# Logits from paired rows of q, k and their squares, projections a step ahead, and a new order of stages, in a transformer kernel on one core

## The chip, the cores and the metric

The kernel runs on one core of one Trainium2 chip. The metric is the device time of one execution in microseconds (us), the median over runs. TensorE (PE) multiplies matrices, VectorE (DVE), ScalarE (ACT) and GpSimd (POOL) work elementwise, SyncE (SP) starts the transfers (DMA). Each engine takes its instructions in the order written; engines wait for each other by semaphores.

## What is computed

All of it is float32. `x` has 8 x 1024 tokens of 128 numbers. The result is `x` plus two branches that both read its layer norm:

```python
xn = layernorm(x)
out = xn                                   # branch 1: 6 layers
for l in range(6):                         # 16 heads of 8
    q, k, v = out @ Wq + bq, out @ Wk + bk, out @ Wv + bv
    # per head: u = (q * s) @ omega, nrm = |q * s|^2 / 2
    Q, K = exp(+-u - nrm) / 4              # 16 features a head, for q and for k
    a = causal linear attention(Q, K, v)   # chunks of 128, running sum of K^T v
    h1 = layernorm(out + a @ Wo + bo) * g1 + be1
    out = layernorm(h1 + relu(h1 @ W1 + bf1) @ W2 + bf2) * g2 + be2
e = int8_round(xn / scale) @ weight_q * scale * weight_scale + bias   # branch 2
result = x + out + e
```

## The kernel before

The tokens are cut into NB = 16 blocks of T = 512. A unit is one block in one layer, U = 96 in all. One loop, written for each engine by hand, goes over steps i = -2 to 97, and in each step five units are at different stages: `pre` = i+2 (first 16 only: layer norm of x, its transposition), `f` = i+1 (q, k, v, logits, features), `a` = i (scores, attention, running state), `b` = i-1 (Wo, first layer norm, hidden layer), `c` = i-2 (feed-down, second layer norm, z2 transposed into `x_dim` for the next layer). Branch 2 takes one block in every five steps (`quant(k)`, six stages): its load of `xe` is `quant(0)`.

The logits (`logits`, L307 to L328) multiply q and k (`qk`) by a table of omega (`om`) and add the squares (`sq`) times a constant table: in each half eight products 32x64 with 256 columns from `qk`, then eight from `sq` into the same places. Half of q's and half of k's features lie in one PSUM bank, which is why the host permutes the columns of Wq and Wk. ScalarE makes `qk` and `sq` (`operands`), then `feat` by Exp (`features`).

`attend` (L381) adds cross products (features times running state) and products of masked scores `pw` with the values `vbd`. `Step.wide` (L176) chooses how many of its eight cross-product groups are 64 wide, two products each, and how many 32 wide, four each.

PSUM: X, four banks, holds logits and scores in turn; B, one bank, holds `keys_values` (K^T v) and `attend` in turn; three banks G go round among all other products. `ring` (L195) lists their tenants in the order of TensorE; a product waits until the tenant three places before it is freed (`freed`, L189; `bank`, L286).

The orders around the change. TensorE (L465 on): scores 0, Wo, q, k, scores 1, K^T v, feed-down 0, v, logits, feed-down 1, attend 0, transpositions of z1 and of the keys, hidden 0 and 1, attend 1, hidden 2 and 3, z2, x, attention transposed. VectorE (L729 on): masks 0, `add_rest` (L677) and statistics of t1, masks 1, `add_states` (L649 eight additions, L654 the state spread out), `normalise` z1 (L625), statistics of x, `add_hidden`, `store_values` (L693: v plus bias into `vbd`), `divide` 0, statistics of t2, `normalise` z2, `divide` 1, then branch 2. GpSimd (L809 on): `vep`, `rstd` (L789, L791) for z1, `hs` (L816), `h1` (L820), then `vep`, `rstd` and z0 of a block of x (L795), then `vep`, `rstd` of z2, `xs`, `x_tok`. SP: loads of x and of a layer's weights (L228 to L235), `xe`, stores.

## Time and profile before

| what | value |
|---|---|
| median of three runs | 2287.25 us (2284.22, 2287.25, 2287.3) |
| the profiled execution: its time; its span | 2288.69 us; 2286.9 us |
| mean granted clock of TensorE | 0.997 |
| busy: PE | 2209.5 us, 97%, 60740 products |
| busy: weight loads (beside PE) | 1650.6 us, 72% |
| busy: DVE, ACT, POOL | 1719.9 (75%), 1220.3 (53%), 931.6 us (41%) |
| DMA queue of SP | 28.99 MB, 4.6% of sixteen engines' span |

The span runs from the first to the last instruction of the profiled execution. Products on TensorE are pipelined, so a row of the timeline ends a little after the next one begins; the time of a piece of work is read from the start of its row to the start of the next. "[1.42 <-POOL rstd L791]" behind a row means that the engine was idle 1.42 us before it and that GpSimd's `rstd` ended that.

### The profile page before, as it was taken

The page shows a single profiled execution, that of the slowest core. Times are in us where ns is not written, and L with a number is a line of the kernel's source. Part 1 is how long each engine was busy: PE and PEld are TensorE (multiplying, and loading weights), DVE is VectorE, ACT ScalarE, POOL GpSimd, SP SyncE. Part 2 cuts the span into 40 slices and gives each one's busy share as a digit, 9 for nine tenths or more (in the row PEclk, how much of TensorE's full clock was granted, in tenths as well). Part 3 has the DMA queues.
Part 4 walks back from the last instruction along what each step waited for, and adds up shares of the span by engine and source line. Part 5 has one row for each costly group of instructions (what it writes and reads, how often), then busy time and mean ns, then how long its engine had stood idle before and what let it go on. Part 6 is the DMA issues. An engine that isn't in the chain of part 4 may idle for free.

```text
span 2286.9 us, 134726 instructions
## 1 busy us (share of the span) xinstructions
PE 2209.5 (97%) x60740; PEld 1650.6 (72%) x60740; DVE 1719.9 (75%) x5548; ACT 1220.3 (53%) x2033; POOL 931.6 (41%) x1025
## 2 busy tenths in 40 slices
PE   4999999999999999999999999999999999999996
PEld 3677777777777777777777777777777777777775
DVE  3777878777777777777777777777777777777775
ACT  3455555555555555555555555555554555554542
POOL 3465655343434342424343434343434343333324
PEclk9999999999999999999999999999999999999999
DMA  3000000010000010000001000001000000101011
GB/s 77 18 13 21 18 18 13 4 35 4 13 4 13 4 35 4 13 4 13 4 9 30 13 4 13 4 9 30 13 4 13 4 13 4 31 22 32 22 32 30
DMA packets 52810, 37.59 MB, mean 16 GB/s; under 512 B 2960, under 2 KB 50704, under 8 KB 52240
## 3 DMA queue, kind: packets, MB, share of 16 engines
q1 hardware_dynamic: 52240, 28.99, 4.6%
q8 instruction: 480, 7.86, 1.5%
q14 instruction: 90, 0.74, 0.1%
HBM read 20.59 MB, written 8.39 MB: 13 GB/s over the span
## 4 chain that ended last, share of the span: by engine, by line
PE 91%; POOL 3%; issue 2%; DVE 2%; ACT 1%; DMA 0%; SPq 0%; POOLq 0%; ACTq 0%
PE G L444 16%; PE G L434 16%; PE B L404 9%; PE X L362 9%; PE X L325 9%; PE G L304 7%; PE B L395 6%; PE G L421 4%; PE G L428 4%; PE G L336 4%; PE G L344 3%; PE B L377 3%; PE G L414 2%; DVE pw L633 1%; POOL rstd L791 1%
## 5 line engine op out<-in xcount | busy, mean ns | idle before, releaser
L633 DVE TENSOR_TENSOR pw<-X,cst 128x512 f32<-128x512 f32 x768 | 474.0, 681 | 159.3 <-PE X L362 159.2
L534 ACT ACTIVATE feat<-X 128x512 f32<-128x512 f32 x384 | 198.3, 602 | 538.5 <-PE X L325 538.5
L444 PE MATMUL G<-w,relu 128*128 128x128 f32 x3072 | 393.0, 281 | 0.8 <-ACT relu L550 0.8
L434 PE MATMUL G<-h_dim,w 128*128 128x512 f32 x768 | 377.9, 614 | 9.9 <-ACT h_dim L570 1.7
L444 PEld LDWEIGHTS G<-w,relu 128*128 128x128 f32 x3072 | 357.1, 191 | 41.6 <-issue 35.8
L550 ACT ACTIVATE relu<-G,vec 128x512 f32<-128x512 f32 x384 | 264.1, 688 | 162.4 <-PE G L434 152.1
L789 POOL TENSOR_TENSOR vep<-mv,cst 128x4 f32<-128x4 f32 x224 | 46.0, 205 | 712.0 <-DVE mv L621 712.0
L625 DVE TENSOR_SCALAR z<-t,mv,rstd 128x128 f32<-128x128 f32 x768 | 213.9, 344 | 158.4 <-POOL rstd L791 158.4
L816 POOL TENSOR_TENSOR hs<-z,r 128x512 f32<-128x512 f32 x96 | 122.3, 1274 | 475.2 <-DVE z L625 475.2
L540 ACT ACTIVATE qm<-feat,cst 128x512 f32<-128x512 f32 x384 | 256.6, 725 | 0.0
L362 PEld LDWEIGHTS X<-qm,feat 32*64 32x64 f32 x12288 | 186.2, 131 | 96.4 <-DVE pw L633 75.4
L521 ACT ACTIVATE qk<-G,vec 128x512 f32<-128x512 f32 x192 | 132.2, 688 | 217.3 <-PE G L304 217.3
L404 PE MATMUL B<-vbd,pw 128*32 128x18 f32 x24576 | 245.0, 186 | 2.9 <-issue 2.9
L362 PE MATMUL X<-qm,feat 32*64 32x128 f32 x12288 | 232.8, 279 | 7.0 <-DVE pw L633 3.9
L404 PEld LDWEIGHTS B<-vbd,pw 128*32 128x32 f32 x24576 | 230.2, 109 | 12.0 <-issue 3.5
L791 POOL TENSOR_TENSOR rstd<-vep,cst 128x4 f32<-128x4 f32 x224 | 228.6, 1020 | 17.5
L434 PEld LDWEIGHTS G<-h_dim,w 128*128 128x128 f32 x768 | 130.1, 189 | 125.1 <-issue 69.9
L304 PE MATMUL G<-x_dim,w 128*128 128x512 f32 x384 | 184.4, 603 | 2.1 <-ACT x_dim L592 2.1
L395 PEld LDWEIGHTS B<-st,feat 128*64 128x64 f32 (+1 forms) x3780 | 112.3, 126 | 94.1 <-issue 74.7
L835 POOL TENSOR_TENSOR xs<-z,r 128x512 f32<-128x512 f32 x96 | 121.9, 1269 | 118.2 <-DVE z L625 118.2
L617 DVE BATCH_NORM_STATS2 stats<-t 128x6 f32<-128x128 f32 x768 | 166.6, 281 | 3.4
L649 DVE TENSOR_TENSOR cum<-cum,B 128x36 f32<-128x36 f32 x720 | 137.6, 191 | 21.3
(69 smaller groups left out, 3315.2 us busy)
## 6 DMA issues: line engine op xcount, KB each, us to landing
xin<-in_x SPq DMA_DIRECT2D x16, 256.0 KB, 4.1
xe<-in_x SPq DMA_DIRECT2D x16, 256.0 KB, 3.2
result<-res SPq DMA_DIRECT2D x16, 256.0 KB, 2.4
xin<-result SPq DMA_DIRECT2D x16, 256.0 KB, 4.1
result<-x_tok SPq DMA_DIRECT2D x16, 256.0 KB, 3.9
w<-in_W SPq DMA_DIRECT2D x12, 256.0 KB, 4.7
r<-in_rows SPq DMA_DIRECT2D x6, 448.0 KB, 3.6
w<-in_Wq SPq DMA_DIRECT2D x6, 64.0 KB, 2.2
```

The lines of the kernel that those rows point to most:

```text
L304: mm(bank("qk"[j], f)[:, :], weights(f, (W_Q, W_K)[j]), x_dim[:, f % NB, :], start=True, stop=True)\
L325: last = mm(X_bank[64 * part:64 * part + 64, 256 * j:256 * j + 256], coef, src[rows4, j, 256 * at:256 * at + 256], start=term == 0, stop=t ...
L362: last = mm(X[HC * h:HC * (h + 1), row, at:at + P].rearrange("p (v t) -> p v t", v=2), feat[rows4[row], a % 2, 1, g, tok], qm[rows4[row], ...
L395: mm(B[size * t:size * (t + 1), at:at + 8 * D1], feat[:, a % 2, 0, g, n * P + HC * cp + tok:n * P + HC * cp + tok + size], st[:, 2 * n + c ...
L404: last = mm(B[32 * t:32 * t + 32, 0:2 * H * D1].rearrange("p (c h k) -> p c h k", c=2, h=H)[:, :, head, :], pw[:, m, row, at:at + 32], vbd ...
L434: mm(bank(("h0", "h1", "h2", "h3")[k], b)[:, :], weights(b, W_1 + k * P), h1_dim[:, :], start=True, stop=True)\
L444: last = mm(to[:, n * P:(n + 1) * P], relu[:, k, n * P:(n + 1) * P], weights(c, W_2 + k * P), start=(k == 0), stop=(k == FB - 1))
L540: act.activation(qm[:, g, e, :], feat[:, f % 2, 0, g, :], ACT.Copy, scale=cst[:, C_EVEN + e:C_EVEN + e + 1])\
L550: act.activation(relu[:, k, :], bank_of[("h0", "h1", "h2", "h3")[k], b][:, :], ACT.Relu, bias=vec[:, b // NB, V_BF1 + k:V_BF1 + k + 1]).th ...
L625: last = v.tensor_scalar(dst[:, n * P:(n + 1) * P], src[:, n * P:(n + 1) * P], mv[:, i, n, 0:1], rstd[:, i, n:n + 1], ALU.subtract, ALU.mult)
L633: v.tensor_tensor(pw[:, m, row, :].rearrange("p (a t) -> p a t", a=8), X[:, row, :].rearrange("p (a t) -> p a t", a=8), cst[:, C_CAUSAL:C_ ...
L791: g_.tensor_tensor(rstd[:, i, :], vep[:, i, :], pow4, ALU.pow).then_inc(s[signal], 1)
```

## The change

- Logits: for each unit SP starts 32 transfers of 32 KB that set 16 rows of `qk` and the 16 rows of `sq` that belong to them beside each other in a new buffer `pairs`. They wait for the logits of the unit before and for `operands` of their own. The logits are then 16 products, 32x32 on different tiles, of 512 columns, with one table that holds omega and the constants; they wait for the transfers. q's and k's features lie in banks of their own (`qf`, `kf`), and the host no longer permutes columns.
- q and k are projected a step ahead (`p` = i+2), `pre` moves to i+3, and z2's transposition to unit `d` = i-3, so to the next step. Steps begin at -3. `operands` waits for the transfers of the unit before.
- `attend` has 32-wide cross products only; `hidden` and `project` can be cut into two or four products along the columns (`pieces`), by a running count `due`.
- `keys_values` is of unit f, behind attend 1, in a G bank that `add_states` frees; the eight additions are now at the end of VectorE's step, `spread_states` stays where it was.
- `store_values` goes from ahead of `divide` 0 to behind z2's `normalise`; the statistics of t2 go ahead of `divide` 0.
- `hs` and `xs` are gone; GpSimd multiplies and adds in place in `h1` and `x_tok`. The orders of TensorE and ScalarE are new; ScalarE's is now: `operands` of q, `x_dim`, features, `store_keys`, `h1_dim`, first query masks, `operands` of k, hidden 0 and 1, second query masks, hidden 2 and 3, `a_dim`.

```diff
-                self.pre, self.f, self.a, self.b, self.c = unit(2, NB), unit(1), unit(0), unit(-1), unit(-2)
+                self.pre, self.p, self.f, self.a, self.b, self.c = unit(3, NB), unit(2), unit(1), unit(0), unit(-1), unit(-2)
+                self.d = unit(-3, U - NB)
                 self.more = self.c is not None and self.c < U - NB
-                self.wide = 6 + (self.pre is not None) + 2 * (self.quant(4) is not None) - (i >= U - NB + 2)
-                if i < 3:
-                    self.wide = (0, 0, 6)[max(i, 0)]
-                self.wide = min(self.wide, 8)
...
-        steps = [Step(i) for i in range(-2, U + 2)]
...
+        steps = [Step(i) for i in range(-3, U + 2)]
...
+        due = FIRST_DUE
+        for g in steps[1:]:
+            if g.i > 0:
+                due += 16 - 9 * (g.pre is not None) - 18 * (g.quant(4) is not None) + 9 * (g.d is None)
+            products = [u for u in (g.b, g.b, g.b, g.b, g.p, g.p) if u is not None]
+            extra = min(max(due // 4, 0), 3 * len(products))
+            due -= 4 * extra
+            g.pieces = [1] * 6
+            for k in range(6):
+                if (g.b if k < 4 else g.p) is not None:
+                    g.pieces[k] = 4 if extra >= 3 * len(products) else 2 if extra else 1
+                    extra -= g.pieces[k] - 1
+                    products.pop()
...
+        freed = {"wo": ("t1_ready", 1, 1), "q": ("operands_ready", 4, 2), "k": ("operands_ready", 4, 4), "kv": ("state_added", 0, 0),
...
-            for what, u in (("wo", g.b), ("q", g.f), ("k", g.f), ("ff", g.c), ("v", g.f), ("eT", g.quant(4)), ("z1", g.b),
-                            ("kt0", g.f), ("kt1", g.f), ("h0", g.b), ("h1", g.b), ("h2", g.b), ("h3", g.b),
-                            ("e", g.quant(4)), ("z2", g.c if g.more else None), ("x0", g.pre), ("att", g.a)):
+            for what, u in (("wo", g.b), ("ff", g.c), ("q", g.p), ("z2", g.d), ("eT", g.quant(4)), ("kt0", g.f), ("kt1", g.f),
+                            ("z1", g.b), ("v", g.f), ("k", g.p), ("h0", g.b), ("h1", g.b), ("kv", g.f), ("h2", g.b), ("h3", g.b),
+                            ("e", g.quant(4)), ("x0", g.pre), ("att", g.a)):
...
+                if g.p is not None:
+                    ck.wait("logits_ready", g.p - 1, 4, 4)
+                    for j in range(2):
+                        for term in range(2):
+                            src = (qk, sq)[term]
+                            ck.wait("operands_ready", g.p, 4, 2 * j + term + 1)
+                            for i in range(NG):
+                                row = 32 * (2 * j + i) + 16 * term
+                                for c in range(4):
+                                    at = HC * i + 16 * c
+                                    sp.dma_start(pairs[row:row + 16, c, :], src[at:at + 16, j, :])\
+                                        .then_inc(s[f"paired{2 * j + i}"], 16)
...
-                if before is not None:
+                if before is not None and before[0] == "kv":
+                    ck.wait_state(before[1], state_adds(before[1]))
+                elif before is not None:
                     name, per, k = freed[before[0]]
                     ck.wait(name, before[1], per, k)
...
-            def project(f, j):
+            def wide(to, coef, src, pieces):
+                n = T // pieces
+                for k in range(pieces):
+                    last = mm(to[:, k * n:(k + 1) * n], coef, src[:, k * n:(k + 1) * n], start=True, stop=True)
+                return last
+            def project(f, j, pieces):
...
-                mm(bank("qk"[j], f)[:, :], weights(f, (W_Q, W_K)[j]), x_dim[:, f % NB, :], start=True, stop=True)\
-                    .then_inc(s["projected"], 1)
...
-            def logits(f, half):
-                if half == 0:
-                    ck.wait("operands_ready", f, 4, 4)
-                    pe.wait_ge(s["om_ready"], L)
-                    ck.wait("pw_ready", f - 1, 8, 8)
-                else:
-                    ck.wait("logits_half", f, 1, 1)
-                for term in range(2):
...
-                        for j, part, at in ((0, 0 if low else 1, q_half), (1, 1 if low else 0, 1 - q_half)):
-                            src = (qk, sq)[term]
-                            coef = om[rows4, f // NB, :] if term == 0 else cst[rows4, C_SQ:C_SQ + 64]
-                            last = mm(X_bank[64 * part:64 * part + 64, 256 * j:256 * j + 256], coef,
-                                      src[rows4, j, 256 * at:256 * at + 256], start=term == 0, stop=term == 1,
-                                      tile_position=(32 * row, 64 * part))
...
-                if half == 0:
-                    last.then_inc(s["logits_half"], 1)
+                wide(bank("qk"[j], f), weights(f, (W_Q, W_K)[j]), x_dim[:, f % NB, :], pieces).then_inc(s["projected"], 1)
...
+            def logits(f):
+                if f == 0:
+                    pe.wait_ge(s["om_ready"], L + 1)
+                ck.wait("pw_ready", f - 1, 8, 8)
+                for row in (2, 3, 0, 1):
+                    rows4 = slice(32 * row, 32 * row + 32)
+                    ck.wait(f"paired{row}", f, 128, 128)
+                    for c in range(4):
+                        last = mm(X[32 * c:32 * c + 32, row, :], om[rows4, f // NB, :], pairs[rows4, c, :], start=True, stop=True,
+                                  tile_position=(32 * row, 32 * c))
+                    last.then_inc(s["logits_ready"], 1)
...
-                ck.wait("att_ready", a - 1, 2, 2)
...
+                to = bank("kv", f)
...
-            def attend(a, m, wide):
...
+                    ck.wait("att_ready", a - 1, 2, 2)
...
-                        size = HC if 2 * cp + g < wide else 32
-                        for t in range(P // size):
-                            tok = t * size % HC
-                            n = 2 * m + t * size // HC
+                        for t in range(4):
+                            n, i = 2 * m + t // 2, t % 2
+                            tok = n * P + HC * cp + 32 * i
                             at = (cp * H + 8 * g) * D1
-                            mm(B[size * t:size * (t + 1), at:at + 8 * D1],
-                               feat[:, a % 2, 0, g, n * P + HC * cp + tok:n * P + HC * cp + tok + size],
+                            mm(B[32 * t:32 * t + 32, at:at + 8 * D1], qf[:, a % 2, g, tok:tok + 32],
                                st[:, 2 * n + cp, g, :], start=(cp == 0 and g == 0), stop=False,
-                               tile_position=(0, size * t), skip_group_check=True)
+                               tile_position=(0, 32 * t), skip_group_check=True)
...
                     scores(g.a, 0)
                 if g.b is not None:
                     project_out(g.b)
-                if g.f is not None:
-                    project(g.f, 0)
-                    project(g.f, 1)
+                if g.c is not None:
+                    feed_down(g.c, 0)
                 if g.a is not None:
                     scores(g.a, 1)
-                    keys_values(g.a)
-                if g.c is not None:
-                    feed_down(g.c, 0)
-                if g.f is not None:
-                    values_in(g.f)
-                    logits(g.f, 0)
-                    logits(g.f, 1)
                 if g.c is not None:
                     feed_down(g.c, 1)
+                if g.p is not None:
+                    project(g.p, 0, g.pieces[4])
+                if g.d is not None:
+                    transpose_z("z2", g.d, z2, "z2_ready", "z2_transposed")
+                if g.f is not None:
+                    logits(g.f)
                 if e is not None:
                     transpose_quantised(e)
                 if g.a is not None:
-                    attend(g.a, 0, min(g.wide, 4))
-                if g.b is not None:
-                    transpose_z("z1", g.b, z1, "z1_ready", "z1_transposed")
+                    attend(g.a, 0)
                 if g.f is not None:
                     transpose_keys(g.f, 0)
                     transpose_keys(g.f, 1)
                 if g.b is not None:
-                    hidden(g.b, 0)
-                    hidden(g.b, 1)
+                    transpose_z("z1", g.b, z1, "z1_ready", "z1_transposed")
+                if g.f is not None:
+                    values_in(g.f)
+                if g.p is not None:
+                    project(g.p, 1, g.pieces[5])
+                if g.b is not None:
+                    hidden(g.b, 0, g.pieces[0])
+                    hidden(g.b, 1, g.pieces[1])
                 if g.a is not None:
-                    attend(g.a, 1, max(g.wide - 4, 0))
+                    attend(g.a, 1)
+                if g.f is not None:
+                    keys_values(g.f)
                 if g.b is not None:
-                    hidden(g.b, 2)
-                    hidden(g.b, 3)
+                    hidden(g.b, 2, g.pieces[2])
+                    hidden(g.b, 3, g.pieces[3])
                 if e is not None:
                     multiply_quantised(e)
-                if g.more:
-                    transpose_z("z2", g.c, z2, "z2_ready", "z2_transposed")
                 if g.pre is not None:
                     transpose_z("x0", g.pre, z0, "z0_ready", "z0_transposed")
...
-                ck.wait("logits_ready", f - 1, 4, 4)
+                for i in range(NG):
+                    ck.wait(f"paired{2 * j + i}", f - 1, 128, 128)
...
+            def spread_states(a):
...
                 if g.a is not None:
                     mask_scores(g.a, 1)
-                    add_states(g.a)
+                    spread_states(g.a)
                 if g.b is not None:
                     ck.wait("rstd1", g.b, 1, 1)
                     ck.wait("z1_transposed", g.b - 1, 1, 1)
                     norm_stats(xin[:, g.pre % 2, :], 0, lambda: ck.wait("stats0", g.pre, 4, 4), "stats0", "mv0")
                 if g.c is not None:
                     add_hidden(g.c)
-                if g.f is not None:
-                    store_values(g.f)
+                    ck.wait("t2_ready", g.c, 1, 1)
+                    norm_stats(t2, 2, lambda: ck.wait("stats2", g.c, 4, 4), "stats2", "mv2")
                 if g.a is not None:
                     divide(g.a, 0)
                 if g.c is not None:
-                    ck.wait("t2_ready", g.c, 1, 1)
-                    norm_stats(t2, 2, lambda: ck.wait("stats2", g.c, 4, 4), "stats2", "mv2")
                     ck.wait("rstd2", g.c, 1, 1)
                     if g.c <= U - NB:
                         ck.wait("z2_transposed", g.c - 1, 1, 1)
                     ck.wait("x_scaled", g.c - 1, 1, 1)
                     normalise(z2, t2, 2, "z2_ready")
+                if g.f is not None:
+                    store_values(g.f)
                 if g.a is not None:
                     divide(g.a, 1)
+                if g.f is not None:
+                    add_states(g.f)
                 e = g.quant(0)
                 if e is not None:
```

## Rows read from the trace of the kernel before

**Rows 1.** page, the chain that ended last: share of the span by engine
```profile
PE 91%; POOL 3%; issue 2%; DVE 2%; ACT 1%; DMA 0%; SPq 0%; POOLq 0%; ACTq 0%
```

**Rows 2.** timeline, TensorE, an ordinary step: start, us, line, operation, out<-in, count, [idle]
```profile
1157.19 1.21 PE L362 MATMUL X<-qm,feat 32*64 32x128 f32 x64
1158.33 1.16 PE L421 MATMUL G<-w,a_dim 128*128 128x128 f32 x8
1159.32 1.88 PE L304 MATMUL G<-x_dim,w 128*128 128x512 f32 x4
...
1165.85 0.69 PE L325 MATMUL X<-qk,om 32*64 32x256 f32 x16
...
1168.14 2.05 PE L444 MATMUL G<-w,relu 128*128 128x128 f32 x16
...
1175.48 0.86 PE L395 MATMUL B<-st,feat 128*64 128x72 f32 x24
1176.16 1.26 PE L404 MATMUL B<-vbd,pw 128*32 128x18 f32 x128
1177.36 1.98 PE L434 MATMUL G<-h_dim,w 128*128 128x512 f32 x4
...
1179.61 0.60 PE L414 MATMUL G<-cst,a_tok 128*128 128x128 f32 x4
1180.14 0.36 PE L362 MATMUL X<-qm,feat 32*64 32x128 f32 x8
```

**Rows 3.** timeline, TensorE, a step with a block of x
```profile
103.47 1.21 PE L362 MATMUL X<-qm,feat 32*64 32x128 f32 x64
...
127.05 1.21 PE L362 MATMUL X<-qm,feat 32*64 32x128 f32 x64
```

**Rows 4.** timeline, VectorE, the ordinary step
```profile
1158.40 2.48 DVE L633 TENSOR_TENSOR pw<-X,cst 128x512 f32<-128x512 f32 x4 [1.65 <-PE X L362]
...
1165.09 1.77 DVE L649 TENSOR_TENSOR cum<-cum,B 128x36 f32<-128x36 f32 x8
...
1168.17 1.11 DVE L625 TENSOR_SCALAR z<-t,mv,rstd 128x128 f32<-128x128 f32 x4
...
1170.84 1.40 DVE L693 TENSOR_TENSOR vbd<-G,r 64x512 f32<-64x512 f32 x2
...
1175.93 1.12 DVE L625 TENSOR_SCALAR z<-t,mv,rstd 128x128 f32<-128x128 f32 x4 [1.42 <-POOL rstd L791]
...
1178.09 0.42 DVE L667 TENSOR_TENSOR a_tok<-B,rden 128x256 f32<-128x256 f32 x1
```

**Rows 5.** timeline, GpSimd, the ordinary step
```profile
1170.72 1.29 POOL L820 TENSOR_TENSOR h<-hs,r 128x512 f32<-128x512 f32 x1
1174.59 0.21 POOL L789 TENSOR_TENSOR vep<-mv,cst 128x4 f32<-128x4 f32 x1 [2.58 <-DVE mv L621]
```

**Rows 6.** timeline, TensorE, step i = 0, cross products 32 wide alone
```profile
52.21 0.71 PE L395 MATMUL B<-st,feat 128*32 128x72 f32 x32 [0.24 <-DVE a_tok L667]
52.74 0.52 PE L404 MATMUL B<-vbd,pw 128*32 128x18 f32 x39
54.10 0.94 PE L404 MATMUL B<-vbd,pw 128*32 128x18 f32 x89 [0.85 <-issue]
```

**Rows 7.** timeline, GpSimd, the step with a block of x
```profile
119.41 3.13 POOL L795 TENSOR_SCALAR z<-xin,mv,rstd 128x128 f32<-128x128 f32 x4
```

**Rows 8.** timeline, SP's queue, weight loads of layer 1
```profile
26.98 0.43 SPq L230 DMA_DIRECT2D w<-in_Wv  x1
27.46 0.43 SPq L231 DMA_DIRECT2D r<-in_rows  x1
```

**Rows 9.** page, DMA issues: count, size, us from issue to landing
```profile
xe<-in_x SPq DMA_DIRECT2D x16, 256.0 KB, 3.2
```

**Rows 10.** groups by line: count, busy us, mean ns, idle before
```profile
L617 DVE BATCH_NORM_STATS2 stats<-xe 128x6 f32<-128x128 f32 x64 | 13.8, 279 | 0.0
L717 DVE TENSOR_SCALAR qe<-qe 128x512 f32<-128x512 f32 x16 | 21.2, 1322 | 0.5
```

137 lines of the change are left out of this document (65 added, 72 removed).

## The prediction

> **What bounds the kernel now.** I read the chain of work that ended last first: 91% of it is TensorE, nothing else over 3% [rows 1]. TensorE is full, so a time comes from what it has to do in a step. Then the timeline of TensorE over one step, from the first scores to the next first scores: 1157.19 to 1180.14, 22.95 us, one product after the other without a gap [rows 2]. This step stands for some 80; the eleven steps i = 2 to 12 that also normalise a block of x under both orders take 23.58 us (103.47 to 127.05) [rows 3]. Then the timelines of VectorE and GpSimd over the same step, because the change moves work there. The reader is to see where they wait: VectorE stands 1.65 us before the first scores, 1.42 us for `rstd` [rows 4], GpSimd 2.58 us for `mv` [rows 5]. They have slack today only because each result is used late. The profiled execution's span of 2286.9 is the base; with what lies around it that run took 2288.69, the median of the runs is 2287.25, and 2287 serves for all three here.
>
> **TensorE's gain.** The logits take 2.29 us now, 1165.85 to 1168.14 [rows 2]: four sets of eight products 64 wide over 256 columns, some 0.57 us each. The new form is sixteen 32x32 products over 512 columns, each on a tile of its own, in four banks. I have no row of that form. Below: 0.57 us, one of today's four sets. Above: 2.3, no gain. I take 1.1, two sets, since each product has twice the columns. Gain 1.2. The cross products of attend 1 take 0.68 us now (1175.48 to 1176.16) [rows 2]; with 32-wide tiles alone they took 0.53 (52.21 to 52.74) [rows 6]. Gain 0.15, twice a step. The splitting of hidden and project products I put at 0.15, from 0 to 0.3; no row shows it. So TensorE's work falls to about 21.6 us a step. If nothing else bound, that were 94 full steps x 1.35 = 127 us.
>
> **The new chain.** Three G banks go round; a product waits until the tenant three places earlier is freed. In the new order the ring reads v, k, h0, h1: the second hidden product takes the bank of v, which `store_values` frees. That is today queued ahead of the first division; it moves behind `normalise` of z2, which waits for GpSimd's `rstd2`, which stands behind hs and h1 on GpSimd. Behind h1 on TensorE are queued attend 1, kv, h2, h3, the transposition of att and the next scores: all of TensorE. So each step now contains a loop through three engines. Its parts, from the start of scores 0:
> - to the first mask 1.21 (1157.19 to 1158.40) [rows 2, 4]
> - VectorE from the first mask to the end of z1: 1158.40 to 1168.17 + 1.11 = 1169.28, so 10.88 [rows 4]. Of this the eight state additions, 1.77, leave here, 9.11; they return below
> - GpSimd's hs and h1 to 1170.72 + 1.29 = 1172.01, 2.73 [rows 5]; add_hidden and the statistics of t2 lie beside them, since both feed-down halves now stand early
> - `vep` and `rstd`, from 1174.59 to the start of z2 at 1175.93: 1.34 [rows 4, 5]
> - z2 1.12, store_values 1.40 [rows 4]
> - one hidden product, half of the pair's 1.98, less the tail that overlaps what follows: 0.94 [rows 2]
> - attend 1: 0.53 + 1.20 (1176.16 to 1177.36) = 1.73 [rows 2, 6]
> - division 1: 1177.36 to 1178.09 + 0.42 = 1178.51, 1.15 [rows 2, 4]
> - the state additions, now at the end of VectorE's step, 1.77 [rows 4]: they do lie on the loop, for the bank of att is that of kv, which they free
> - transposition of att 0.53 (1179.61 to 1180.14) [rows 2], and some 0.1 of latencies.
>
> Sum: 1.21 + 9.11 + 2.73 + 1.34 + 2.52 + 0.94 + 1.73 + 1.15 + 1.77 + 0.53 + 0.1 = 23.1. So an ordinary step takes 23.1 against 22.95: TensorE's 1.35 us become waiting, mostly ahead of h1. 80 ordinary steps (with the last layer's) x 0.15 = **+12**.
>
> **Steps with a block of x.** There GpSimd has z0 between h1 and `rstd2`: 3.13 us [rows 7] and a second `vep`, `rstd` of 1.34. In today's order only z2, used late, hangs on that. In the loop it adds 4.47, less nothing: h1 to the end of the step then runs along TensorE (x0's transposition breaks the tie of att to kv) and costs about the same. 23.1 + 4.5 = 27.6 against 23.58, x 11 = **+44**.
>
> **SP's queue.** 32 transfers a step wait for the logits of the same step to have read `pairs`, and everything behind them in SP's order waits too. An issue took 0.48 us from one to the next whatever its size (26.98 to 27.46, 64 and 448 KB) [rows 8]; no row shows one of 32 KB from 16 partitions. Bounds: 0.1 (only a fraction of the row) and 0.48; I take 0.48, the only row. 32 x 0.48 = 15.4 us. The logits end some 9.7 into the step: scores 1.14 (1157.19 to 1158.33), Wo 0.99 (to 1159.32), feed-down 2.05, scores 1.14, feed-down 2.05, q half of 1.88, one transposition 0.53, logits 1.1, less 0.2 of tails that overlap [rows 2]. So the issues end at 25.1, the last lands, with the 3.2 us of 256 KB, by 28.3 [rows 9]; the next step's logits come at 23.1 + 8.6 = 31.7. The pairs are hidden by 3.4 us; that cover goes only from 0.59 us an issue. ScalarE's operands now wait for the pairs of the step before, with the features queued behind them; those of its first half are down earlier still, and q's product, which it needs anyway, comes 7.1 into the step, when the last pair has been down for 1.9. What isn't hidden is the load of `xe`, which is issued behind them every fifth step. Today SP runs ahead and VectorE finds it there (0.0 idle before its statistics, row `stats<-xe`) [rows 10]. After: 25.1 + 3.2 = 28.3, while VectorE comes to it at about 23.1, and the next masks, part of the loop, stand behind it. 5.2 us, in the 13 such steps without a block of x; in the three with one the step is 27.6 long and hides it: 13 x 5.2 = **+68**. The weight loads at a layer's start push the pairs by 7 x 0.48 = 3.4, just what the cover holds.
>
> **Start.** Ahead of the first logits there is no earlier step to hide the 32 issues and a landing: 15.4 + 3.2 = 18.6, less the 1.2 that the logits save: **+17**.
>
> **Quantised work on VectorE.** It stands at the queue's end, ahead of the next masks. The longest, 1.32 us x 16 [rows 10], now delays the loop; 16 x 1.3 = **+21**. The other quantised work there has shorter rows and lies within the 1.2 us that VectorE waits for the scores anyway; I leave it at nothing.
>
> **TensorE waiting for nothing (issue).** Behind the 32-wide cross products, attend's dense run broke off and TensorE stood 0.85 us with no releaser (54.10) [rows 6]; in the steady step with wider ones no such gap stands [rows 2]. Both attends are now in that form. Bounds: nothing, and 2 x 0.85 a step. The first falls ahead of the wait at h1, which covers it, the second lies on the loop; half of 0.85 in 98 steps: **+40**. The Trainium skill speaks against this term: "Runtime: NRT & Kernel Launch", section "Instruction fetch mechanics", says that crossing a block boundary of 256 instructions is mostly hidden. If those gaps are such crossings, the row differs from it by 0.85 us; by the rule this term were 0, and the time 2449 instead of 2489.
>
> **Sum.** 2287 + 12 + 44 + 68 + 17 + 21 + 40 = 2489; I say **2490**.
>
> **The rivals.**
> - *Forecast*, the loop binds, `xe` late: 2430 to 2530 (issue gaps 0 to 85 instead of 40, the loop 0.2 us either way). Chance 0.60.
> - *SP's issues are cheap.* If a 16-partition issue takes 0.15 us, all 32 take 5, `xe` is in time and the start costs 6: 2490 - 68 - 11 = 2411. For: only 32 KB each. Against: 64 and 448 KB cost the same. 0.15.
> - *TensorE stays the bound (faster).* The mechanism: `store_values` is done before TensorE comes to h1, 1.4 us earlier than the sum says; it decides once VectorE and GpSimd run the loop in 21.6 instead of 23.1. For: each of their rows was taken while TensorE shared banks with them, and masks or z1 could start earlier when scores 1 ends earlier. Against: VectorE has no gap between the first mask and z1 [rows 4], so nothing starts earlier. 2287 - 127 + 17 = 2177. Chance 0.11.
> - *Gaps land in the open*: at split products and scores too, a second 0.85 and two like it where products are split, 1.7 us a step more in all 98: 2490 + 167 = 2657. 0.09.
> - *Sixteen products don't run together*: 4 us instead of 1.1, less the 1.4 of waiting at h1: +1.5 x 96, 2634. For: no row of that form. Against: today's sets of eight already run together, in 0.57 us. 0.03.
> - *Nothing changes* (loop 1 us shorter, steps with x paid back): 2287. 0.02.
>
> **How the numbers follow.** The likeliest is 2490. The range 2350 to 2600 holds the forecast (0.60), cheap issues (0.15) and the near part of the open gaps (0.05). Faster 0.11, within 0.2% 0.02, slower 0.87; 0.2%, about 5 us, is what a measurement of this kernel can tell.
>
> **What would show it.** TensorE idle ahead of the second hidden product, released by VectorE's `vbd`, 1 to 1.5 us in ordinary steps and 5 in those with x; ordinary steps of 23.1; logits of about 1.1; every fifth step near 28 with VectorE idle before `stats<-xe`, released by a DMA; issues on SP 0.48 apart, ending after the step. TensorE at 97% with steps of 21.6 would make it wrong at the root; issues under 0.3 apart would take away the 68.

## The result: 29% slower, and the profile after

The changed kernel takes 2943.68 us (median of four runs, 2935.67 to 2948.86), against 2287.28 for the kernel before: a ratio of 1.2871, with a 95% interval of 1.2834 to 1.2908. The direction was forecast; the size was not. The forecast was 203 us more and the range ended at 2600; it became 656 more. The profiled execution has a span of 2933.8 us at a mean granted clock of 0.915.

In the chain that ended last, which was 91% TensorE [rows 1], the page of after shows SP's queue, TensorE's own "issue" and VectorE beside it:

```profile
PE 53%; SPq 21%; issue 11%; DVE 9%; DMA 3%; POOL 2%; ACT 1%; POOLq 0%; ACTq 0%; DVEq 0%
```

TensorE's busy time rose from 2209.5 to 2331.1 us although it has less to do, which already says that part of it ran at a lower clock. What it waited for, from the waits of TensorE (us in total, times, longest), first the longest row of `issue` of before, then the longest rows of after:

```profile
PE B L404 <- issue: 2.9, 6, 0.9
```
```profile
PE G L393 <- issue: 173.9, 95, 2.8
PE B L418 <- issue: 163.7, 95, 3.3
PE X L378 <- DVE pw L652: 143.5, 18, 11.2
PE X L345 <- DMA pairs<-sq: 31.3, 17, 15.2
PE G L323 <- DVE vbd L715: 24.9, 7, 3.9
```

The wait that the prediction set first, for `vbd` ahead of h1, is the smallest of these five. The two of 95 times are waits for nothing that the trace shows, one in `keys_values` (L393) and one in `attend` 0 (L418), in each step; all such waits of the kernel before sum to 5.0 us.

Measured from first scores to first scores, the 647 us between the two spans lie as follows.

| part | before, us | after, us | sum |
|---|---|---|---|
| up to the first scores | 36.1 | 55.3 | +19.2 |
| steps i = 0 and 1 | | | +16.6 |
| 11 steps with a block of x | 23.58 [rows 3] | median 31.3 | +92 |
| 14 steps without x that wait for `xe` (i = 13, 18, ... 78) | as ordinary ones | median 38.5 | +220 |
| 68 ordinary steps | 22.95 [rows 2] | median 27.4 | +298 |

**An ordinary step.** Timeline of TensorE of after (start, us, line, operation, count, [idle before]):

```profile
1407.20 2.11 PE L345 MATMUL X<-pairs,om 32*32 32x512 f32 x32
1409.24 0.71 PE L410 MATMUL B<-st,qf 128*32 128x72 f32 x32
1409.76 1.29 PE L418 MATMUL B<-vbd,pw 128*32 128x18 f32 x114
1412.04 0.31 PE L418 MATMUL B<-vbd,pw 128*32 128x18 f32 x14 [0.98 <-issue]
...
1421.86 0.33 PE L393 MATMUL G<-vbd,ktok 128*32 128x36 f32 x15 [1.72 <-issue]
1422.12 2.80 PE L323 MATMUL G<-h_dim,w 128*128 128x256 f32 x8
...
1425.71 1.61 PE L378 MATMUL X<-qm,kf 32*64 32x128 f32 x64
...
1434.58 1.76 PE L345 MATMUL X<-pairs,om 32*32 32x512 f32 x32
```

and SP's queue beside it:

```profile
1409.49 6.21 SPq L274 DMA_DIRECT2D pairs<-qk  x8
1415.74 5.71 SPq L274 DMA_DIRECT2D pairs<-sq  x8
1421.49 6.18 SPq L274 DMA_DIRECT2D pairs<-qk  x8
1427.71 6.07 SPq L274 DMA_DIRECT2D pairs<-sq  x8
1436.52 3.46 SPq L274 DMA_DIRECT2D pairs<-qk  x5
```

Two things are to be seen. First, TensorE breaks off twice, 0.98 and 1.72 us, and what follows the second break is slow: hidden products 2.80 us, where eight of the same form take 1.99 at full clock in a later run (`xe` first, half of the pairs, `FIRST_DUE = 94`), and scores 1.61 instead of 1.21 [rows 2], with a mean granted clock of 0.68 (the windows below). Second, SP's 32 issues take from 1409.49 to 1433.78, 24.3 us, 0.76 each. The logits wait for the last transfer to land and end at 1436.27, and at once the next 32 begin: a loop of 27.0 us through SP and the logits. Each of the two could by itself make a step of about 27; which one holds it is what the first experiments ask.

**A step that waits for `xe`.** The queue of SP, VectorE and TensorE in such a step of after:

```profile
1213.91 5.01 SPq L274 DMA_DIRECT2D pairs<-sq  x8
1219.03 0.53 SPq L280 DMA_DIRECT2D xe<-in_x  x1
```
```profile
1222.15 0.87 DVE L636 BATCH_NORM_STATS2 stats<-xe 128x6 f32<-128x128 f32 x4 [11.28 <-DMA xe<-in_x]
```
```profile
1225.96 2.25 PE L378 MATMUL X<-qm,kf 32*64 32x128 f32 x64 [10.30 <-DVE pw L652]
1228.13 3.78 PE L457 MATMUL G<-w,relu 128*128 128x128 f32 x16
...
1233.25 1.14 PE L345 MATMUL X<-pairs,om 32*32 32x512 f32 x32
1234.32 0.72 PE L410 MATMUL B<-st,qf 128*32 128x72 f32 x32
1234.85 1.27 PE L418 MATMUL B<-vbd,pw 128*32 128x18 f32 x115
```

This is the chain that was forecast, twice as long: `xe` is issued behind the 32 pairs, VectorE stands 11.28 us for it, and the masks behind it hold TensorE 10.30 us. Then it is slow as well: scores 2.25 and feed-down 3.78 us, against 1.21 and 2.05 [rows 2]. The windows of after show why (stretch, its us, busy us of PE, PEld, DVE, ACT, POOL with counts, granted clock, DMA share, GB/s):

```profile
1225.90:1231.70 5.80, 5.74 (x80) 5.44 (x81) 5.42 (x16) 0.00 (x0) 1.22 (x2) 0.50 0.01 4
1421.90:1427.30 5.40, 5.40 (x92) 4.29 (x92) 3.15 (x14) 1.97 (x3) 0.00 (x0) 0.68 0.21 47
1427.30:1434.50 7.20, 7.20 (x112) 6.29 (x110) 7.09 (x19) 0.25 (x1) 1.22 (x2) 1.00 0.20 44
```

After the long wait the clock is at 0.50, the lower of its two levels (1.2 GHz), for 5.8 us, which costs 1.04 + 1.73 = 2.8 us; in the stretch behind the break of 1.72 us (second line) its mean is 0.68, in part at 0.50 and in part at full by the trace's record of the clock; behind that (third line) it is full again.

### The profile page after: what moved, and what is told of

The parts are those of the page before. It is cut to its first block, busy times and chain, and to the rows that moved or that the text cites. A ratio compares the mean times of both kernels' runs of the same rounds, so it can differ in the third digit from the quotient of the medians.

```text
span 2933.8 us, 137737 instructions
## 1 busy us (share of the span) xinstructions
PE 2331.1 (79%) x60748; PEld 1860.8 (63%) x60748; DVE 1696.7 (58%) x5549; ACT 1201.7 (41%) x2033; POOL 921.9 (31%) x1025
## 4 chain that ended last, share of the span: by engine, by line
PE 53%; SPq 21%; issue 11%; DVE 9%; DMA 3%; POOL 2%; ACT 1%; POOLq 0%; ACTq 0%; DVEq 0%
SPq L274 21%; PE G L323 14%; PE G L457 7%; PE B L418 7%; PE X L378 6%; DVE pw L652 4%; PE X L345 3%; PE B L410 3%; PE G L360 3%; PE G L352 2%; PE G L393 2%; PE G L442 2%; DMA xe<-in_x 2%; PE G L435 2%; DVE stats L636 1%
## 5 line engine op out<-in xcount | busy, mean ns | idle before, releaser
L323 PE MATMUL G<-h_dim,w 128*128 128x256 f32 (+2 forms) x1380 | 432.6, 459 | 27.4 <-DVE vbd L715 24.9
L418 PE MATMUL B<-vbd,pw 128*32 128x18 f32 x24576 | 308.9, 189 | 163.8 <-issue 163.7
L418 PEld LDWEIGHTS B<-vbd,pw 128*32 128x32 f32 x24576 | 283.7, 112 | 181.8 <-issue 173.2
L378 PE MATMUL X<-qm,kf 32*64 32x128 f32 x12288 | 252.2, 293 | 144.5 <-DVE pw L652 143.5
L323 PEld LDWEIGHTS G<-h_dim,w 128*128 128x128 f32 x1380 | 274.4, 213 | 142.8 <-issue 55.5
L378 PEld LDWEIGHTS X<-qm,kf 32*64 32x64 f32 x12288 | 203.4, 139 | 174.3 <-DVE pw L652 146.7
L554 ACT ACTIVATE qm<-qf,cst 128x512 f32<-128x512 f32 x384 | 257.6, 730 | 0.0
L393 PE MATMUL G<-vbd,ktok 128*32 128x36 f32 x6144 | 110.2, 207 | 173.9 <-issue 173.9
L669 DVE TENSOR_TENSOR cum<-cum,G 128x36 f32<-128x36 f32 x720 | 137.9, 192 | 179.3 <-PE G L393 158.1
L841 POOL TENSOR_TENSOR h<-z,r 128x512 f32<-128x512 f32 x96 | 122.7, 1278 | 327.0 <-DVE z L644 323.6
L560 ACT ACTIVATE ktok<-G 128x512 f32<-128x512 f32 x192 | 107.4, 596 | 250.7 <-PE G L360 250.7
L323 PE MATMUL G<-x_dim,w 128*128 128x512 f32 (+2 forms) x488 | 203.6, 519 | 3.1 <-ACT x_dim L608 3.1
L393 PEld LDWEIGHTS G<-vbd,ktok 128*32 128x32 f32 x6144 | 87.8, 113 | 185.1 <-issue 181.8
```

Of the source, the lines that this page charges most:

```text
L323: last = mm(to[:, k * n:(k + 1) * n], coef, src[:, k * n:(k + 1) * n], start=True, stop=True)
L378: last = mm(X[HC * h:HC * (h + 1), row, at:at + P].rearrange("p (v t) -> p v t", v=2), kf[rows4[row], g, tok], qm[rows4[row], g, :, tok], ...
L393: last = mm(to[32 * t:32 * t + 32, at:at + 4 * D1], ktok[:, g, n * P + 32 * t:n * P + 32 * t + 32], vbd[:, f % 2, n, head:head + 2, :], st ...
L418: last = mm(B[32 * t:32 * t + 32, 0:2 * H * D1].rearrange("p (c h k) -> p c h k", c=2, h=H)[:, :, head, :], pw[:, m, row, at:at + 32], vbd ...
L554: act.activation(qm[:, g, e, :], qf[:, f % 2, g, :], ACT.Copy, scale=cst[:, C_EVEN + e:C_EVEN + e + 1])\
L669: v.tensor_tensor(dst.rearrange("p (k e) -> p k e", e=D1), cum[:, a % 2, c, :].rearrange("p (k e) -> p k e", e=D1), term, ALU.add).then_in ...
```

## The experiments

In the expectations, S is the theory that SP's issues of the pairs hold the step, R the theory that TensorE's breaks do. Each time below is of one execution, beside one of the kernel before (2284.70 to 2288.40 us), but for the last experiment, where it is the median of four. R is more than "it waits for nothing": counted along TensorE's queue in the trace of after (weight loads, products and semaphore waits, 123,068 in all), 189 of the 190 waits in the two rows of `issue` begin 193 instructions past a multiple of 256. And the page lists a queue that carries instructions:

```profile
q8 instruction: 480, 7.86, 1.2%
```

480 packets of 16.4 KB, and 123,068 / 480 = 256. So TensorE seems to run out of instructions, at a place that comes once in 256. The trace's record of that queue's packets bears it out: of the 188 gaps over 0.5 us at this place each ends 1.2 to 1.6 us after a packet has landed, of the 79 others only one. And in none of the fourteen traces of this study do two packets of that queue start less than 3.2 us apart. `FIRST_DUE`, the first value of the running count `due`, moves these places: each piece fewer that a product is cut into takes four instructions out.

**`xe` first.** SP issues the load of `xe` ahead of the pairs.

```diff
                 if g.p is not None:
+                    e = g.quant(0)
+                    if e is not None:
+                        ck.wait("ze_ready", e - 1, 1, 1)
+                        ck.wait("x_shifted", e - 1, 1, 1)
+                        sp.dma_start(blocks(xe[:, :]), x_v[e, :, :, :]).then_inc(s["xe_loaded"], 16)
                     ck.wait("logits_ready", g.p - 1, 4, 4)
...
-                    sp.dma_start(blocks(xe[:, :]), x_v[e, :, :, :]).then_inc(s["xe_loaded"], 16)
```

> The changed kernel with one edit: SP issues the load of xe ahead of the step's 32 pair transfers instead of behind them. In the changed kernel VectorE stood 11.3 us for xe in every fifth step, and such a step took about 39.5 us against 27.3 for its neighbours. Theory S (the 32 issues of SP, 0.75 us each, set the ordinary step: 24 us of issues, 2.2 us to landing, 0.8 us of the last logits, 27.1 in all) and theory R (TensorE's two breaks a step where its instructions are refilled, 1.9 us each, set it) both expect the 16 long steps to fall to the length of their neighbours and the ordinary steps to stay: 2944 - 16 x 12 = 2750 us (2700 to 2790). If the long steps came from something else (the quantised work itself, the slow clock), they stay above 33 us and the time above 2850.

Measured: 2752.0 us. The wait for `pw` falls from 143.5 to 3.5 us, and the long steps from 38.5 to 27.4; ordinary steps stay at 27.3. So one line of SP's order costs 192 us, and the term's mechanism is right. This order is kept in all that follows on the changed kernel but one.

**The breaks moved, the pairs kept.**

```diff
-FIRST_DUE = 166
+FIRST_DUE = 98
```

> The changed kernel with one constant changed, FIRST_DUE 98 instead of 166: 17 pieces, 68 instructions fewer in TensorE's queue ahead of the steady steps, so that every later place at which 256 instructions are full moves by 68. All the breaks in which TensorE waited for nothing stood at the same place of a count in 256s. Both theories expect the breaks inside attend 0 and K^T v to go (from 1.9 us each to under 0.5). Theory R: ordinary steps fall from 27.3 to about 23.5 and the time by 95 x 3.7, to about 2590. Theory S: the step is set by SP's issues, the logits merely wait longer for their pairs, ordinary steps stay at 26.8 to 27.3 and the time at 2880 to 2945.

Measured: 2864.59 us, 79 less. Waits of TensorE:

```profile
PE X L345 <- DMA pairs<-sq: 135.1, 109, 15.2
PE B L418 <- issue: 90.8, 75, 2.5
```

One of the two breaks a step is gone, not both as was expected, yet the ordinary step only falls from a mean of 27.5 to 27.0: the logits now wait for the pairs, 109 times instead of 17. That is S, below the interval that it gave, in part because the steps with x gain too (31.3 to 29.8).

**Half of the pairs, breaks kept.** `xe` first, and 16 of the 32 transfers left out; tiles 2 and 3 of `pairs` stay zero, so half of the logits are not computed.

```diff
-                                for c in range(4):
+                                for c in range(2):
```

> The kernel with xe first, with 16 of the 32 pair transfers left out (tiles 2 and 3 of each row group keep zeros, so half of the features are those of a zero row; all products run as before). It adds no traffic, where the route over device memory added some. Theory S: SP's issues take 12 us instead of 24, its loop ends in time, and the ordinary step falls from 27.3 to the prediction's loop of 23.1 plus the break of 1.9 in K^T v that lies on it: 25.0 (24.5 to 25.5), time about 2560 (2510 to 2610). Theory R (the breaks set the step): nothing changes, 27 and 2750.

Measured: 2720.02 us, only 32 less than with `xe` first; ordinary steps 27.3, as before. TensorE hardly waits for transfers, and the breaks are all there:

```profile
PE G L393 <- issue: 180.4, 95, 3.1
PE B L418 <- issue: 162.5, 95, 3.1
...
PE X L345 <- DMA pairs<-sq: 6.6, 1, 6.6
```

This is the result that R expected, 30 us off. So neither S nor R alone: two limits of nearly the same length stand side by side, and to take one away leaves the other. That the step is 27.3 and not TensorE's work (some 21.9, see below) plus 3.6 of breaks, 25.5, lies for the most part in the clock: its record has TensorE at 0.50 for part of these steps, worth some 1.3 us a step (an estimate: TensorE's busy time weighted with the share of the clock that was missing).

**Both taken away.** Half of the pairs, `xe` first, and `FIRST_DUE = 94`.

> The same with FIRST_DUE 94: by a count of instructions against the durations of the steady step, the place at which no two refills come nearer than 3.6 us. The half transfers again leave out tiles 2 and 3. Expected: both breaks under 0.5, and the prediction's loop in the open: ordinary steps 23.1 (22.8 to 23.5) with TensorE idle ahead of the second hidden product, released by vbd, 0.7 to 1.5 us; steps with a block of x 27.6; time 2380 (2340 to 2420). Rival (TensorE binds, no such loop): steps under 22.3, time under 2260.

Measured: 2499.48 us, 253 below `xe` first, where the two edits by themselves gave 32 and 79 (the 79 with a constant of 98 and `xe` still behind the pairs). Part of the difference is the clock. Its mean is 0.982 here, against 0.946 with `xe` first and 0.944 with half of the pairs beside, and TensorE's busy time is 2162.1 us, against 2297.3 and 2263.1. By the estimate above the lowered clock cost 137 us with `xe` first, 143 with half of the pairs beside, 141 in a later run with all pairs and `FIRST_DUE = 94`, and 33 here: to take away one limit did not give it back, to take away both did. The time is still some 120 us over what was expected. Ordinary steps are 24.7, and now the forecast's loop comes to light, in the chain that ended last, in waits and in the timeline:

```profile
DVE 44%; PE 28%; POOL 14%; issue 13%; DMA 0%; ACT 0%; SPq 0%; POOLq 0%; DVEq 0%; ACTq 0%
```
```profile
PE G L323 <- DVE vbd L717: 116.4, 78, 5.4
PE B L418 <- issue: 105.6, 84, 3.6
...
1207.18 1.13 PE L323 MATMUL G<-h_dim,w 128*128 128x256 f32 x4 [1.01 <-DVE vbd L717]
...
1210.69 0.56 PE L418 MATMUL B<-vbd,pw 128*32 128x18 f32 x43 [1.03 <-issue]
```

h1 waits for `store_values` (`vbd`), as forecast, and one break a step is left, now in `attend` 1. It lies on that loop: 23.1 + some 1.3 (105.6 / 84) = 24.4 of the 24.7.

**The loop cut.** As above, with `store_values` put back ahead of z2, behind `divide` 0.

```diff
                     divide(g.a, 0)
+                if g.f is not None:
+                    store_values(g.f)
                 if g.c is not None:
                     ck.wait("rstd2", g.c, 1, 1)
...
-                if g.f is not None:
-                    store_values(g.f)
```

> The same as the run before it with store_values moved ahead of the z2 normalise on VectorE, right behind the first division; half of the pairs left out again. If the tie of v's bank to z2 is the loop, as predicted, ordinary steps fall from 23.1 to TensorE's own 21.6 to 22.3 and the steps with x from 27.6 to under 24.5: time 2180 (2130 to 2250). If another tie of the same length stands behind it (the additions that free the bank of att, masks 0 behind them), steps stay at 22.8 to 23.1 and the time above 2300.

Measured: 2362.96 us. The wait for `vbd` is gone, ordinary steps fall to 23.4 and those with x from 29.9 to 24.2. That the time is 183 over what was expected has its reason in what is left:

```profile
PE B L418 <- issue: 118.2, 96, 2.7
PE G L466 <- DVE t L707: 25.7, 16, 2.6
PE G L428 <- DVE cum L671: 18.2, 62, 0.4
```

The one break did not shrink with the wait ahead of it, and two small waits on VectorE took part of the rest (the transposition of quantised rows for `add_hidden`'s bank, attention transposed for the additions). By its time the run falls where the expectation put the other tie, the additions that free the bank of the attention (above 2300); the waits show that tie (L428, for `cum`) with 18.2 us only.

**All 32 pairs again, on SP; and six of them on ScalarE.** The last kernel with all transfers restored, and then with six of the 32 started by ScalarE.

```diff
-                                for c in range(4):
+                                for c in range(4) if j + term < 2 else (3,):
...
+                        for c in range(3):
+                            act.dma_start(pairs[80 + 32 * i:96 + 32 * i, c, :], sq[at:at + 16, 1, :])\
+                                .then_inc(s[f"paired{2 + i}"], 16)
```

> All 32 pair transfers again, on SP, with the other three edits kept: xe first, FIRST_DUE 94, store_values ahead of z2. Against the run with half of the transfers (2363 us, ordinary steps 23.3) only the 16 further issues on SP differ. Theory S: 32 issues of 0.75 and a landing bind at 27.0 (26.5 to 27.5) a step, TensorE waits ahead of the logits for pairs, time 2363 + 80 x 3.7 = 2660 (2610 to 2710). If the issues had room (theory R alone), nothing changes: 2363 (2340 to 2390).

> The same, with 6 of the 32 transfers (rows of k's squares) started by ScalarE at the top of the next step, where it waits for q's product anyway; SP keeps 26. All work is done. Theory S: SP's loop falls to 26 x 0.75 + 2.2 + 0.8 = 22.5, under the 23.3 of the other limits, and the time to that of the run with half of the transfers: 2370 (2340 to 2430). If what costs is the moving of the bytes and not their issue on one queue, it stays above 2600.

Measured: 2689.01 and 2402.52 us. The waits for the pairs, of the first and then of the second kernel:

```profile
PE X L345 <- DMA pairs<-sq: 173.8, 146, 14.3
```
```profile
PE X L345 <- DMA pairs<-sq: 25.7, 19, 13.5
...
1205.24 5.10 ACTq L575 DMA_DIRECT2D pairs<-sq  x6
```

With `xe`, the forecast's loop and one of the breaks cleared away SP's loop still makes a step of 27.05 us; six issues fewer on SP bring it to 23.7. The chain that ended last in the first kernel says the same:

```profile
SPq 67%; PE 14%; DMA 7%; issue 7%; ACT 3%; DVE 1%; POOL 0%; POOLq 0%; ACTq 0%
```

On ScalarE the six issues shown take 0.85 us each (0.63 is the median of all, 0.79 the mean), in a gap in which it has nothing to do. This is the fastest version that does all of the work, and it is 5% slower than the kernel before (2288.40 beside it).

**Fewer, larger transfers.** `xe` first; q, k and squares go to device memory in four writes of 256 KB a step and come back in eight reads of 128 KB, so 12 issues instead of 32. Then the same with `FIRST_DUE = 98`.

```diff
+                            sp.dma_start(scr[j, term, :, :], (qk, sq)[term][:, j, :]).then_inc(s["spilled"], 16)
...
+                                sp.dma_start(pairs[row:row + 16, :, :],
+                                             scr[j, term, HC * i:HC * i + HC, :].rearrange("(c p) t -> p c t", p=16))\
```

> The kernel with xe first, and the pairs made by 12 transfers a step instead of 32: four of 256 KB write q, k and their squares to device memory, eight of 128 KB read them back as pairs. Nothing else differs. Theory S: the SP loop goes, ordinary steps fall from 27.3 to what TensorE needs with its breaks, 21.6 + 3.7 = 25.3 (24.8 to 25.8), and the time to about 2500 (2440 to 2560). Theory R: ordinary steps stay at 27 and the time at about 2740.

> The kernel with xe first and 12 transfers, and FIRST_DUE 98. Both causes named so far are gone. The prediction's loop (masks, z1, h1 on GpSimd, rstd2, z2, store_values, second hidden product) then binds: ordinary steps of 23.1 (22.8 to 23.5), TensorE idle ahead of the second hidden product, released by VectorE's vbd, 1 to 1.5 us, steps with a block of x at 27.6, time 2370 (2340 to 2400). The rival, that TensorE's own work binds and the loop has room: steps of 21.6 to 22.0, no such wait, time under 2250.

Measured: 2791.23 and 2769.9 us, both above every figure that was expected. SP is no longer the limit (an issue takes 0.32 to 0.43 us in most cases), and the breaks grew instead, in the second to 266.7 us at L419, the longest 4.3. One of them, with SP's queue beside it:

```profile
1207.78 1.73 SPq L279 DMA_DIRECT2D pairs<-scr  x4
```
```profile
1216.14 0.79 PE L419 MATMUL B<-vbd,pw 128*32 128x18 f32 x44 [3.78 <-issue]
```

The packet of instructions for this place starts at 1213.73 and lands at 1214.80 by the trace's record of that queue; the four reads of `pairs` have landed by 1213.91. That the larger transfers hold it up is likely from this order in time, but no run changes that alone.

**Breaks without any pairs.** The kernel before, with the cross products of steps 0 and 1 (in the second kernel of step 0 alone) 64 wide instead of 32: 128 and 64 instructions fewer on TensorE, ahead of steps that stay as they are.

```diff
-                    self.wide = (0, 0, 6)[max(i, 0)]
+                    self.wide = (8, 8, 6)[max(i, 0)]
```

> The kernel before with one edit: in steps 0 and 1 the cross products of attend are 64 wide instead of 32 wide, 32 products (128 instructions on TensorE's queue) fewer in all; every steady step is untouched, but the places at which 256 instructions are full move by 128. If the breaks come from two refills that follow too soon on each other in a dense stretch, the steady steps get two breaks of 1.7 to 1.9 us and go from 22.95 to 26.4, time 2600 (2500 to 2650). If the breaks in the changed kernel came from its pair transfers disturbing the refill, nothing changes here: 2285 (2270 to 2300).

> The kernel before with the cross products of attend 64 wide in step 0 alone: 16 products, 64 instructions fewer ahead of the steady steps, half the shift of the run before_shift (2558 us, about 3 us of breaks a step). By a count of instructions against the durations of the steady step, the five refills of a step stand 4.6, 6.2, 2.9, 4.9 and 4.2 us apart here, against 1.8, 7.9, 1.6, 4.5 and 7.1 in before_shift and never under 3.95 in the kernel before. If the breaks are refills that follow within some 3.4 us, one break of 0.5 to 1.4 a step is left, and the time is 2360 (2320 to 2420). If any shift does the same harm, about 2560; if before_shift was slow for another reason, 2285.

Measured: 2558.39 and 2297.19 us, against 2286. Waits of TensorE, of the first and then of the second:

```profile
PE B L377 <- issue: 85.8, 55, 2.6
PE B L404 <- issue: 56.6, 104, 1.0
PE G L444 <- issue: 42.8, 30, 4.3
```
```profile
PE B L404 <- issue: 6.9, 14, 1.0
PE B L377 <- issue: 4.2, 3, 1.8
```

The first is the clearest result of the study: 273 us for the loss of 128 instructions in two early steps, in a kernel without pairs, with the order of before. 214 of them are waits in TensorE's five rows of `issue`, nearly all behind a packet that has just landed, as above (159 of 160 gaps), and TensorE's busy time grows by 66 (2209.5 to 2275.3) while the granted clock falls from 0.997 to 0.987. R is a cause by itself, and it depends on where in the step each 256th instruction falls. The second is a miss (at least 2320 was expected): by the count of the expectation its nearest places are 2.9 us apart, and they hardly break, so "breaks below 3.4 us", which was the rule behind that expectation, is too simple.

**Everything at once.** All that had shown up: eight issues on ScalarE, k and the transposition of z1 moved up on TensorE, K^T v between h0 and h1 with its additions ahead of `divide` 1, `add_hidden` earlier, `FIRST_DUE = 106`.

```diff
-FIRST_DUE = 94
+FIRST_DUE = 106
...
-                            ("z1", g.b), ("v", g.f), ("k", g.p), ("h0", g.b), ("h1", g.b), ("kv", g.f), ("h2", g.b), ("h3", g.b),
+            for what, u in (("wo", g.b), ("ff", g.c), ("q", g.p), ("z2", g.d), ("eT", g.quant(4)), ("k", g.p), ("z1", g.b),
+                            ("kt0", g.f), ("kt1", g.f), ("v", g.f), ("h0", g.b), ("kv", g.f), ("h1", g.b), ("h2", g.b), ("h3", g.b),
```

> All work done. The changed kernel with each cause found so far taken out at once: xe first; SP keeps 24 pair transfers and ScalarE starts 8 where it waits anyway; k's second projection and z1's transposition moved up behind attend 0, so that the second hidden product no longer takes v's bank; store_values ahead of z2, K^T v between the hidden products 0 and 1 with its additions ahead of division 1, add_hidden ahead of z1; FIRST_DUE 106, where by a count of instructions no two refills of TensorE come nearer than 3.4 us. Against the run with six transfers on ScalarE (2402 us, ordinary steps 23.5 with one break of 1.4 and 0.4 of waiting for the additions): breaks under 0.5, no wait for vbd or the additions, ordinary steps 22.2 (21.8 to 22.6), time 2402 - 95 x 1.3 - 16 x 1.3 = 2258 (2220 to 2310), on or just under the kernel before. If the break in attend 1 stays, 2380.

Measured: 2508.66 us, a ratio of 1.0981 (1.0963 to 1.1); 106 slower than with six issues on ScalarE and 251 over what was expected. Waits of TensorE:

```profile
PE B L417 <- issue: 101.6, 96, 3.3
PE G L392 <- issue: 67.6, 96, 1.5
PE G L359 <- ACT sq L539: 50.6, 91, 0.8
```

A break of 0.9 us stayed in `attend` 1 (L417). 0.7 us ahead of K^T v (L392) came in: it now stands one product behind v, whose values VectorE has to store first. The profile puts this wait down to `issue`, but in 95 of the 96 cases K^T v starts 0.10 us after VectorE's second store of `vbd` ends, and the waits do not stand at the place of the breaks. So this one is a wait for VectorE. And the second transposition of the keys (L359) waits for its bank, which k's product, moved up, now holds until ScalarE's squares are down. The order that would free it of all three was not found.

## Why the prediction was wrong in size

By its own steps:

- **TensorE's gain: right.** Logits take 1.07 us (1233.25 to 1234.32), 1.1 was said; cross products 0.53 (1234.32 to 1234.85). With `xe`, the loop and half of the pairs out of the way the ordinary step is 23.4 with 1.3 + 0.2 of idle time in it, so some 21.9 of work, against 21.6. It never came to bind.
- **The new chain: right, but hidden.** h1 does wait for `vbd`, 1.5 us on average where the rest is cleared away (116.4 / 78), as much as was said; and moving `store_values` takes 137 us off. In the changed kernel itself the wait is mostly covered by longer limits, which is why its row is 24.9 us.
- **Steps with x:** 27.6 was said, 31.3 came. The extra against an ordinary step, 3.9, is near the 4.5 of the sum; the rest is the ordinary step's own excess.
- **SP's issues: the step that failed first.** 0.48 us was the top of the range as well as the value, from transfers of other forms [rows 8]. The 3072 pair issues of after take 0.59 us in the median, but 409 of them 0.95 to 2.0; the mean is 0.70, and 0.76 from one to the next in the step shown. The prediction named 0.59 as the point at which the cover is gone, and put the issues at nothing in an ordinary step. With 0.76 its own sum gives 32 x 0.76 = 24.3, and with a landing and the logits the loop of 27.0: 80 x 3.9 = +312 where it had +12. The trace of before holds such long issues too, 8 of its 129 at 0.99 to 2.89 us, which the one row used as the price does not show. The rows of before had no transfer from 16 partitions to 16 others; a bound from rows of another form needed room above, not only below.
- **`xe`: mechanism right, size a third.** 5.2 us a time was said, 15.7 came, in 14 steps and not 13: under the new order step 13 has no block of x. Nor is the load hidden in the two steps that do have one (39.0 and 36.8 us beside a median of 31.3). In the step shown TensorE's wait is 10.3 of that and the lowered clock 2.8; the rest is what ordinary steps lose too. The load's place behind the pairs' longer issues is the cause of the wait, since moving it ahead ends it. The clock, 2.8 x 14 = 39 us by that step, was not in the sum.
- **Breaks: mis-sized, and in the open.** Half of 0.85 us a step was said (+40), (173.9 + 163.7) / 95 = 3.6 us came, ahead of h1 as well as behind it. The Trainium skill ("Runtime: NRT & Kernel Launch", section "Instruction fetch mechanics") says that such crossings are mostly hidden; in the kernel before they are (5.0 us of `issue` in all), in this order they are not (337.6 us in the two rows), and there the measurement decides. The rival "gaps land in the open" (2657) had the mechanism, at half the size, and was given 0.09.
- **The cases were taken as one or the other.** The likeliest error was not in one rival but in two together: SP's loop and the breaks, each enough for about +300 us by the runs that leave one of them.
- **The clock behind the breaks was in no term.** The estimate made above for half of the pairs gives the changed kernel 1.2 us in an ordinary step and 185 us in all.
- **Start:** +17 said, +19.2 came. The 16.6 of steps 0 and 1 were not foreseen. Step 0 takes 35.7 us with `xe` first and 25.9 with half of the pairs beside, so most of them are the pairs as well.
- **Quantised work on VectorE:** +21 was said for the next masks. What shows once the rest is gone is 25.7 us, 16 times 1.6, at another place: the transposition of quantised rows waits for `add_hidden`.

What stays open: why an issue of 16 partitions to 16 partitions costs more than one from device memory, and why one in eight takes 0.95 us and more; what besides the distance between places decides whether TensorE breaks off; and whether an order exists that keeps the gain. The best version with all of the work still holds 114.7 us of breaks, as much as it is behind the kernel before.

## What to carry to other kernels

Price each DMA issue by its form, and where a queue's issues come near a step's length, put the one load that somebody waits for ahead of them. A full TensorE of many small products also lives on its instructions arriving in time: after any change in their number or order look for "issue" waits that come in every step, and count where along the queue they stand. When an edit that removes a visible wait gains little, remove the next one as well before you give up the theory: here 32 and 79 us alone became about 250 together, in part because TensorE's clock came back only then.

## What was not expected of the hardware

- An issue on SP of 32 KB from 16 partitions to 16 others took 0.59 us in the median in the changed kernel and 0.95 to 2.0 in 409 of 3072 cases; transfers from or to device memory, of up to 448 KB, took 0.39 to 0.58 there, by the median of each form. On ScalarE the same form took 0.63 in the median and 0.79 on average.
- TensorE stood still 1.8 us on average (337.6 us in 190 waits), in 189 of them 193 instructions past a multiple of 256 on its queue, and 128 instructions fewer in two early steps cost a kernel 273 us.
- The packets of 256 instructions start at least 3.2 us apart in every trace here, and a gap at that place ended 1.2 to 1.6 us after one had landed in the changed kernel.
- After a wait of 10.3 us the granted clock stood at 0.50 for 5.8 us; a break of 1.72 us was followed by 5.4 us at a mean of 0.68.
